# A stack of attention and feed-forward stages: part of the second stage's token work done inside the first, with shared output strips

### What is the reference?

```python
# layer 0a: sigmoid attention, 16 heads of 16, no normalising of the probabilities
x = x + concat_heads(sigmoid(q @ k.T / 4) @ v) @ Wo      # q from layernorm(x), k and v from ctx
# layer 0b: mixture of depths on xn = layernorm(x)
w = xn @ router_w + router_b                             # one number for each token
top = the 64 tokens of each batch with the highest w
# attention and feed-forward over the chosen tokens alone, weighed by w, put back in x
# layer 2a: autocorrelation attention
corr = irfft(rfft(q) * conj(rfft(k)))                    # k = ctx @ Wk; real DFT as products with a cosine/sine basis
```

### What does the change do?

In the first stage, two groups of 4 heads share one set of strips: the values of one lie in the first 16 columns of each strip and those of the other in the second, zeros in the rest, and both accumulate in one bank. The output product then sums over 2 blocks, and the bank is copied out every 8 units, no longer every 4. Tiles for a split of the probabilities that was never used are gone. GpSimd folds the four context batches in the first stage, from the copy that lies there already; VectorE norms and weighs the tokens of batches 0 to 2 there. The second stage norms and weighs batch 3 alone, loads no context, and no longer waits for the seven small loads before the weighing. The biases of the key rows come last in the spectrum's tasks, and are added after the gather. The first 4 tasks stand ahead of the turned weights in TensorE's order (9 before), 10 more ahead of the slot columns, and 4 between these and the gather. The basis no longer stays in SBUF; it is loaded in the second and again in the fifth stage.

```diff
 sigmoid_attention_stage
-        wo = st.sb("wo", [P, HG, D])
-        oT = st.sb("oT", [P, 2, HG, S])
+        wo = st.sb("wo", [P, DC, D])
+        oT = st.sb("oT", [P, 2, DC, S])
...
             tokens(3)
+            weights.sync(sp, small_in)
             sp.wait_ge(c0_ready, 1)
+            sp.wait_ge(folded, 2)
             context(2)
             sp.wait_ge(c_ready, 1)
+            sp.wait_ge(folded, 4)
             context(3)
...
             norm.pool(pool, 0)
             context(1)
+            fold(0)
+            fold(1)
             context(2)
             norm.pool(pool, 1)
             context(3)
+            fold(2)
+            fold(3)
             norm.pool(pool, 2)
             norm.pool(pool, 3)
+            for b in range(B - 1):
+                weights_norm.pool(pool, b)
...
-                    for g in range(HG):
-                        last = nc.tensor.matmul(ps[:, bank, 0:D], oT[:, b % 2, g, tile(i)], wo[:, g, :],
-                                                start=(g == 0), stop=(g == HG - 1))
+                    for c in range(DC):
+                        last = nc.tensor.matmul(ps[:, bank, 0:D], oT[:, b % 2, c, tile(i)], wo[:, c, :],
+                                                start=(c == 0), stop=(c == DC - 1))
...
-                if j == 0 and n >= TT:
-                    pe.wait_ge(rows_out, n // TT)
+                if j == 0 and g % 2 == 0 and n:
+                    pe.wait_ge(rows_out, n // (2 * TT))
...
+                    last = nc.tensor.matmul(ps[r:r + 32, AV_BANK, :], v[:, b % 2, j, g % 2 * 8 + g // 2 * 4 + head, :, :],
+                                            prob[:, n % KEPT, head, :], start=(j == 0 and g % 2 == 0),
+                                            stop=(j == TT - 1 and g % 2 == 1), tile_position=(0, r))
...
-                    last = V.tensor_copy(v[:, b % 2, js, :, 0, :], own)
+                    for t in range(2):
+                        last = V.tensor_copy(v[:, b % 2, js, 8 * t:8 * t + 8, t, :], own[:, :, 8 * t:8 * t + 8, :])
...
+            for b, start in ((0, 2 * PAIRS + 9), (1, 3 * PAIRS + 9), (2, 3 * PAIRS + 13)):
+                first, second = weights.parts(weights_norm, dve, b, b, xa_ready)
+                weighing |= {start: lambda b=b, first=first: (
+                                 dve.wait_ge(side_free, number["out", b, TT - 1] + 1), first()), start + 1: second,
+                             start + 2: lambda b=b: (dve.wait_ge(xa_ready, b + 1), weights.weigh(b, junk[:, b], weighed))}
...
-                if n >= 2 and (n - 2) % TT == TT - 1:
+                if n >= 2 and (n - 2) % (2 * TT) == 2 * TT - 1:
                     rows(n - 2)
...
 KeySpectrum
-    TASKS = [("map", 0, 0), ("bias", 0, 0)] + sum(
+    TASKS = [("map", 0, 0)] + sum(
         [[("keys", b, i) for i in range(2)] + ([("rows", b - 1, i) for i in range(2)] if b else []) for b in range(B)], []
-    ) + [("rows", B - 1, i) for i in range(2)]
-    EARLY = 9
+    ) + [("rows", B - 1, i) for i in range(2)] + [("bias", 0, 0)]
+    EARLY, LATE = 4, 14
...
+    def pool_fold(self, pool, b, ctxT, folded):
+        G = self.nc.gpsimd
+        first, second = ctxT[:, :, 0:D], ctxT[:, :, D:S]
+        G.tensor_tensor(self.cfT[:, b, :, 0:D], first, second, ALU.add).then_inc(folded, 1)
+        G.tensor_tensor(self.cfT[:, b, :, D:S], first, second, ALU.subtract).then_inc(folded, 1)
...
+class TokenWeights:
...
+    def parts(self, norm, dve, it, b, ready):
+        return norm.parts(dve, it, lambda j: self.core.x[:, b * TT + j, :], lambda j: self.xa[:, b * TT + j, 0:D], ready)
+
+    def weigh(self, b, junk, done):
+        for j in range(TT):
+            last = self.nc.vector.scalar_tensor_tensor(
+                out=junk[:, j, :], in0=self.xa[:, b * TT + j, 0:D], scalar=1.0, in1=self.rw[:], op0=ALU.mult, op1=ALU.mult,
+                accum_out=self.xa[:, b * TT + j, D:D + 1])
+        last.then_inc(done, 1)
...
 mixture_of_depths_stage, TensorE
             pe_s.done(last, "w_rows")
-            keys.tensor(pe, keys.EARLY, len(keys.TASKS))
+            keys.tensor(pe, keys.EARLY, keys.LATE)
             ve_s.wait(pe, "slots")
...
             pe_s.done(last, "slot_cols")
+            keys.tensor(pe, keys.LATE, len(keys.TASKS))
+            ve_s.wait(pe, "numbers")
             ve_s.wait(pe, "pick")
             pe.wait_ge(keys.kept, len(keys.TASKS))
...
 VectorE
+            for part in weights.parts(norm, dve, 0, B - 1, xn_ready):
+                part()
+            dve.wait_ge(xn_ready, 1)
+            weights.weigh(B - 1, junk, weighed)
...
-            for part in range(2):
-                for half in halves:
-                    half[part]()
-            dve.wait_ge(small_in, 16 * 7)
-            for b in range(B):
...
-            link(V.tensor_copy(wrow[:], ps[0:B, 0, :]))
-            ve_s.done(V.tensor_copy(work[:], ps[0:B, 0, :]), "wrow")
+            ve_s.done(V.tensor_copy(work[:], ps[0:B, 0, :]), "work")
...
 autocorrelation_stage
+            sp.dma_start(basis[:], dram["dft_basis"].rearrange("g (j p) f -> p g j f", p=P)).then_inc(w_in["basis"], 16)
             for b in range(B):
                 sp.dma_start(ctxT_back[:, b], dram["ctxT_back"][b].rearrange("(c p) s -> p c s", p=P)).then_inc(back_in[b], 16)
...
+            pe.wait_ge(w_in["basis"], 16)
             for b in range(B):
                 for r in range(TT):
                     spectrum(b, r)
```

More of the change, by code:

```diff
@@ L156, in transpose_tokens, with sigmoid_attention_stage @@
     last.then_inc(inc, 1)
-def sigmoid_attention_stage(core, split_pairs):
+def sigmoid_attention_stage(core, keys, weights):
     nc, dram, ps = core.nc, core.dram, core.ps
@@ L223, in sigmoid_attention_stage @@
         side_full, side_free = st.sem("side_full"), st.sem("side_free")
-        scores_full, prob_ready, p_hi_ready, p_lo_ready = (
-            st.sem(n) for n in ("scores_full", "prob_ready", "p_hi_ready", "p_lo_ready"))
+        scores_full, prob_ready = st.sem("scores_full"), st.sem("prob_ready")
         av_done, rows_out = st.sem("av_done"), st.sem("rows_out")
+        folded, small_in = st.sem("context_folded"), st.sem("small_in")
+        xa_ready, weighed = st.sem("xa_ready"), st.sem("tokens_weighed")
         block = st.block()
@@ L236, in _, with matrix @@
         def _(sp):
-            def weights(n):
+            def matrix(n):
                 sp.dma_start(raw[n][:], dram[f"l0x_{n}"].rearrange("(c p) n -> p c n", p=P)).then_inc(raw_in[n], 16)
@@ L247, in _ @@
             context(0)
-            weights("wk")
+            matrix("wk")
             tokens(0)
-            weights("wv")
-            weights("wq")
+            matrix("wv")
+            matrix("wq")
             sp.dma_start(lo_rows[:], dram["lo_rows"]).then_inc(lo_rows_in, 16)
@@ L355, in weigh @@
                     pe.wait_ge(v_zeroed, 1)
-                if j == 0 and n >= TT:
-                    pe.wait_ge(rows_out, n // TT)
[L358 to L369, removed]
+                if j == 0 and g % 2 == 0 and n:
+                    pe.wait_ge(rows_out, n // (2 * TT))
+                pe.wait_ge(prob_ready, 2 * n + 2)
+                for head in range(4):
+                    r = 32 * head
+                    last = nc.tensor.matmul(ps[r:r + 32, AV_BANK, :], v[:, b % 2, j, g % 2 * 8 + g // 2 * 4 + head, :, :],
+                                            prob[:, n % KEPT, head, :], start=(j == 0 and g % 2 == 0),
+                                            stop=(j == TT - 1 and g % 2 == 1), tile_position=(0, r))
                 last.then_inc(av_done, 1)
@@ L455, in rows @@
                 dve.wait_ge(av_done, n + 1)
[L456 to L463, removed]
+                V.tensor_copy(oT[:, b % 2, g // 2, :], ps[:, AV_BANK, :]).then_inc(rows_out, 1)
             dve.wait_ge(c0_hi, 1)
@@ L476, in _ @@
                 take(task)
+            dve.wait_ge(small_in, 16 * 3)
             following = {}
+            weighing = {}
+            for b, start in ((0, 2 * PAIRS + 9), (1, 3 * PAIRS + 9), (2, 3 * PAIRS + 13)):
[3 more added lines that the diff above has]
+                             start + 2: lambda b=b: (dve.wait_ge(xa_ready, b + 1), weights.weigh(b, junk[:, b], weighed))}
             for n in range(ALL + 1):
@@ L488, in _ @@
                     following.pop(n % PAIRS)()
-                if n in split_no:
-                    split(n)
+                if n in weighing:
+                    weighing[n]()
             rows(ALL - 1)
+            dve.wait_ge(weighed, B - 1)
             for task in after:
@@ L532, in begin @@
-        self.folded, self.full, self.kept = st.sem("ctx_folded"), st.sem("key_rows_full"), st.sem("key_rows_kept")
-        self.biased = st.sem("key_rows_biased")
+        self.wqT = part(DC, W).rearrange("p (c w) -> p c w", c=DC)
+        self.wkT = part(DC, D).rearrange("p (c w) -> p c w", c=DC)
+        self.basis = part(2, 2, D).rearrange("p (g j f) -> p g j f", g=2, j=2)
```

(80 more changed lines are left out.)

65 lines of the change are left out of this document (20 added, 45 removed).

### What did one profiled run look like?

How to read it: one execution, slowest core, us unless ns; L and a number is a source line. 1 busy time by engine, 2 the same in 40 slices (tenths; PEclk the granted TensorE clock), 3 DMA queues, 4 the chain that set the end, 5 groups by cost and what they waited for, 6 DMA issues and landing times. The chain is left out here.

```text
span 1889.8 us, 30403 instructions
## 1 busy us (share of the span) xinstructions
PE 1583.3 (84%) x10566; PEld 1053.1 (56%) x10566; DVE 1037.6 (55%) x2711; ACT 846.0 (45%) x1756; POOL 529.7 (28%) x570
## 2 busy tenths in 40 slices
PE   5999787873657768984999999999999954999994
PEld 2233366652335546762457556656746634888883
DVE  6543375457685463346784585377366455444443
ACT  2667424122731111323774577277367512555551
POOL 2000120001231043534074047008405405333321
PEclk8999887787878888995999999999999976999997
DMA  3000220021024024765033013004202214677775
GB/s 128 1 1 1 62 76 12 1 90 46 1 103 147 25 75 141 249 214 185 1 119 105 1 61 141 24 1 143 94 1 84 72 49 154 230 233 233 233 226 167
DMA packets 90831, 185.62 MB, mean 98 GB/s; under 512 B 10672, under 2 KB 56368, under 8 KB 90360
## 3 DMA queue, kind: packets, MB, share of 16 engines
q1 hardware_dynamic: 73176, 125.59, 20.4%
q0 software_dynamic: 17536, 58.51, 9.0%
HBM read 145.74 MB, written 44.40 MB: 101 GB/s over the span
## 5 line engine op out<-in xcount | busy, mean ns | idle before, releaser
L3458 ACT ACTIVATE l3x_prob<-l3x_biased,l3x_neg_max 128x512 f32<-128x512 f32 x256 | 183.8, 721 | 39.4 <-DVE l3x_neg_max L3554 36.0
L3554 DVE CUSTOM_DVE_ANT_0 l3x_biased<-ps,l3x_mask 128x512 f32<-128x512 f32 x256 | 173.4, 681 | 14.2 <-PE ps L3332 7.4
L2913 PE MATMUL ps<-l3f_x_hi,l3f_w 128*128 128x256 f16 x1012 | 171.1, 274 | 3.8 <-DVE l3f_x_lo L3040 2.4
L402 ACT ACTIVATE l0x_prob<-ps 128x1024 f32<-128x1024 f32 x128 | 122.5, 1028 | 80.2 <-PE ps L347 80.2
L3342 PE MATMUL ps<-ident,l3x_prob 128*128 128x128 f32 x1024 | 143.6, 284 | 1.4 <-ACT l3x_prob L3458 1.4
L2913 PE MATMUL ps<-l3f_x_lo,l3f_w 128*128 128x256 f16 x506 | 138.7, 274 | 0.0
L3467 ACT ACTIVATE l3x_probT<-ps 128x512 f32<-128x512 f32 x192 | 112.2, 586 | 43.2 <-PE ps L3342 43.1
L3358 PE MATMUL ps<-l3x_probT,l3x_v 128*64 128x256 f32 x1024 | 124.6, 385 | 5.0 <-ACT l3x_probT L3467 5.0
L3342 PEld LDWEIGHTS ps<-ident,l3x_prob 128*128 128x128 f32 x1024 | 112.7, 143 | 28.2 <-issue 22.2
L3029 DVE TENSOR_TENSOR l3f_h<-l3f_silu,ps 128x256 f32<-128x256 f32 x115 | 48.3, 421 | 140.5 <-ACT l3f_silu L2978 140.4
L2913 PEld LDWEIGHTS ps<-l3f_x_hi,l3f_w 128*128 128x128 f16 x1012 | 99.4, 98 | 18.7 <-issue 4.4
(11 more groups left out here) (623 smaller groups left out, 3589.4 us busy)
## 6 DMA issues: line engine op xcount, KB each, us to landing
l3f_w<-l3f_parts SPq DMA_DIRECT2D x23, 1408.0 KB, 6.6
l3f_w<-l3f_parts SPq DMA_DIRECT2D x23, 768.0 KB, 6.4
l3x_raw<-in_l3f_weights POOLq DMA_DIRECT2D x32, 544.0 KB, 3.9
l3f_parts<-l3x_raw_parts POOLq DMA_DIRECT2D x32, 544.0 KB, 3.2
l2f_w<-in_l2f_w SPq DMA_DIRECT2D x46, 256.0 KB, 3.2
xs_rows<-in_blank_rows SPq DMA_DIRECT2D x1, 5934.0 KB, 25.1
l2f_xs<-xs_rows SPq DMA_DIRECT2D x23, 258.0 KB, 3.2
l2f_y_in<-y_rows SPq DMA_DIRECT2D x8, 512.0 KB, 7.8
```

Of the source, the lines that this page charges most:

```text
L402: nc.scalar.activation(prob[:, n % KEPT, 2 * h:2 * h + 2, :], ps[:, bank:bank + 2, :], ACT.Sigmoid, scale=0.25).then_inc(prob_ready, 1)
L2913: last = nc.tensor.matmul(ps[:, f % RING, g * N:(g + 1) * N], w13[:, i, part, c * 2 * F + at:c * 2 * F + at + P], x[:, i, c, :], start=(n ...
L3458: nc.scalar.activation(prob[:, unit % 4, :], biased[:, unit % 4, :], ACT.Exp, scale=-1.0, bias=neg_max[:, u // 4, u % 4:u % 4 + 1], accum_ ...
L3554: V.tensor_tensor_reduce(out=biased[:, unit % 4, :], in0=ps[:, u % 3, :], in1=mask[:, u % 8 // 2, :], scale=-1.0, scalar=3.0e38, op0=ALU.a ...
```

### What were the times without the change?

| | us |
|---|---|
| median of 3 timed runs | 1890.4 (1888.66 to 1891.0) |
| the profiled execution's own time | 1891.6 |
| its span | 1889.8 |
| PE busy | 1583.3 (84%) |
| DVE busy | 1037.6 (55%) |
| ACT busy | 846.0 (45%) |
| POOL busy | 529.7 (28%) |
| mean granted TensorE clock | 0.909 |

### What did the forecast say?

TensorE was taken to bound the first stage's output-product units, and VectorE's late weights the second stage, with TensorE bounding it afterwards. Sum: 1890.4 - 15 - 12 + 1 = 1864 us, range 1856 to 1873, 8 times in 10.

### What happened to the run time?

Faster: a run takes 1.4% less time than it did.

| | before | after |
|---|---|---|
| median, us | 1890.7 (4 runs, 1888.66 to 1891.71) | 1864.01 (4 runs, 1862.29 to 1870.54) |
| ratio to before | | 0.9859, 95% interval 0.984 to 0.9878 |
| span of the profiled execution, us | 1889.8 | 1863.1 |

Measured again beside other runs of the kernel before (1893.14 us, 7 runs), the changed kernel took 1870.05 us: ratio 0.988, interval 0.9863 to 0.9896. The gain is thus 23 to 27 us. Both medians lie in the forecast range.

A forecast was written before the change was run, and what follows sets the result against it.

The forecast's parts named there:

- 15 us less in the first stage: First stage: shorter output products and closing matmuls, fewer bank copies, less 1 us for a slower opening; 15 us less.
- 12 less in the second: Second stage: gather starts at 266 to 267 us against 276.1 and takes 7.5 us, not 9.7; 12 us less.
- TensorE would take over as the limit: Second stage: the spectrum does not fit ahead of the gather, so TensorE bounds its start, at 266 to 267 us.
- 37 us from the map to the gather: Second stage, TensorE: 16 tasks of 1.8 us, map, bias and turns add to about 37 us from 229.5.
- VectorE's weights: Second stage: with one batch left to norm and weigh, VectorE would be ready after some 7 us, before 27.
- The norming's price: Second stage: VectorE's norming and weighing, cut to a quarter, would take some 7 us instead of 27 after the barrier.
- The cost of the folds in the opening: First stage's opening: the folds on GpSimd may slow it by 1 us.
- A unit with an output product: First stage, TensorE: such a unit falls from 3.46 to 2.5 us; twelve units give 11.5 us.
- The 1 us for fewer copies of the bank: First stage: copying the output products' bank out less often may give 1 us.
- The norming in the output units: First stage: VectorE's added normings, about 5 us a batch, fall into its idle time.
- The strongest way to a slower kernel: GpSimd stretches VectorE, normings hold the output products' bank, the second stage gains nothing: 1895 us; chance of slower 0.03.
- The second basis load: Fifth stage: the basis load stands ahead of that stage's context loads; 1 us more.

### Why the time came out as forecast, and which steps were off

The forecast was 1864 us, from 15 us less in the first stage, 12 less in the second and 1 more in the fifth. Measured were 1864.0 and, in a second set, 1870.05 beside 1893.1 for the kernel before. By the first pair of traces the stages gave 13.3, 12.5 and -0.4 us, and 1.3 us came from stages that the change does not touch.

**The main cause** is two separate savings of like size on two different critical paths.

- *Half the output products in TensorE's busiest units.* With the shared strips alone the kernel took 1880.35 us beside 1893.48, 13.1 us less, all of it in the first stage (224.9 to 211.4 us). The rows account for it: twelve units of 3.46 us became 2.60 us, 10.3 us, and the closing products 7.14 became 3.69, 3.5 us; of these 13.8 us the changed kernel gave back 0.5 by the first output product (105.0 us before, 105.5 after), and 2.2 in its second trace (107.2), where the stage is 11.6 us shorter and not 13.3.
- *The head of the second stage.* The gather starts 41.4 us after the barrier and not 51.2, and takes 7.25 us and not 9.73. Before, it waited for VectorE: norming and weighing of four batches, then the choice of the highest. Now it waits for TensorE, whose 18 spectrum tasks run up to it without a pause for VectorE. With the weights turned ahead of three tasks more, the highest eight started 6.7 us sooner than in the changed kernel's first trace, and the gather at 41.1 us, no sooner. By difference, this part is worth 10.0 us of the whole time (23.1 less 13.1).

**The forecast that TensorE would take over as the limit** held: 266 to 267 us was named, 41 to 42 us after the barrier, against 41.4 in one trace of the changed kernel and 39.1 in the other. That the first number fits so well is partly luck. The forecast gave TensorE 37 us from the map to the gather, with 1.8 us a task and no term for a slow start; the tasks take 1.74 us (3.48 for two), and the whole takes 35.3 us at the full clock. In the first trace the 24 matmuls behind the map took 2.2 us more, for part of them ran at the lower clock, and that made 37.5. VectorE's weights were put at 7 us after the barrier and came at 9.0, which cost nothing, as TensorE turned them only at 15.9. The highest eight began 13 us sooner, and only 10 of these reached the gather.

**The norming's price was only part of VectorE's delay.** The forecast charged the late start of the choice to norming and weighing. With all four batches normed in the second stage but the folds kept in the first, the highest eight started at 24.1 us, not 30.5. Of those 6.4 us, 3.9 came from GpSimd's folds lengthening VectorE's operations beside them, and 1.3 from a wait: GpSimd computes the inverse deviations that the norming needs, and had them behind two folds. The first normings ran 0.5 us longer without the folds; the remaining 1.7 us are copies and fills that the changed kernel makes later or not on VectorE, and a quicker turn. The timeline of the kernel before, VectorE and GpSimd together (start, duration):

```profile
232.51 3.25 POOL L137 TENSOR_TENSOR l0f_rstd<-l0f_var,neg_half 128x8 f32<-128x8 f32 x2
...
234.26 4.58 DVE L130 TENSOR_SCALAR l0f_xa<-x_sb,l0f_mv,l0f_rstd 128x256 f32<-128x256 f32 x8 [1.29 <-POOL l0f_rstd L137]
...
246.78 0.42 DVE L929 SCALAR_TENSOR_TENSOR l0f_junk<-l0f_xa,l0f_rw 128x256 f32<-128x256 f32 x1
247.02 1.30 POOL L562 TENSOR_TENSOR l0f_prob<-l0f_prob 128x512 f32<-128x512 f32 x1 [8.65 <-DMA l0f_prob<-in_ctxT]
...
247.12 1.48 DVE L929 SCALAR_TENSOR_TENSOR l0f_junk<-l0f_xa,l0f_rw 128x256 f32<-128x256 f32 x1
...
248.29 1.44 POOL L563 TENSOR_TENSOR l0f_prob<-l0f_prob 128x512 f32<-128x512 f32 x1
...
248.54 1.47 DVE L929 SCALAR_TENSOR_TENSOR l0f_junk<-l0f_xa,l0f_rw 128x256 f32<-128x256 f32 x1
...
250.05 1.12 DVE L935 COPY l0f_xa<-l0f_number 128x16 f32<-128x16 f32 x1
```

The weighing of one tile, 0.42 us alone, takes 1.48 and 1.47 beside a fold, and a copy of 16 columns 1.12 where it takes 0.18 in the changed kernel; with the addition of the bias behind them (1.12 against 0.24) that makes 3.9 us. The Trainium skill, "SBUF — State Buffer", section "Who interferes with whom", states that a VectorE instruction with two SBUF inputs contends with a GpSimd instruction that reads SBUF, and that one with at most one SBUF input outside the two-port modes does not. The trace agrees with the first on the weighing, and with the second on the casts out of PSUM, which keep their 0.69 us beside the same folds in the opening of the changed kernel. The copy and the addition have one SBUF tensor as input and were lengthened all the same; no run here shows whether they ran in such a mode.

**The cost of the folds in the opening was mis-sized.** It was put at 1 us. With the shared strips but no folds there, the first output product came at 105.3 us in both traces; in the five traces with the folds it came at 105.5, 105.7, 107.2, 108.1 and 108.1, so the cost was 0.2 to 2.8 us. VectorE's norming of batch 0 and the split of a weight matrix behind it took 5.1 to 5.2 us together in the three traces without folds, and 6.1 to 8.0 us in the five with them. How much goes with the moment at which GpSimd starts on the second batch's context. In the changed kernel's first trace, and in the kernel that turns the weights sooner, whose opening has the same program:

```profile
11.91 3.98 DVE L130 TENSOR_SCALAR l0x_xn<-x_sb,l0x_mv,l0x_rstd 128x256 f32<-128x256 f32 x4 [0.94 <-POOL l0x_rstd L137]
12.32 1.22 POOL L282 CAST l0x_c_parts<-l0x_ctxT 128x1024 f16<-128x1024 f32 x1 [0.44 <-DMA l0x_ctxT<-in_ctxT]
```

```profile
11.67 1.03 POOL L282 CAST l0x_c_parts<-l0x_ctxT 128x1024 f16<-128x1024 f32 x1
11.73 5.88 DVE L130 TENSOR_SCALAR l0x_xn<-x_sb,l0x_mv,l0x_rstd 128x256 f32<-128x256 f32 x4 [0.94 <-POOL l0x_rstd L137]
```

Where GpSimd waited for the context's load until 12.3 or 12.4 us (two traces), its first fold came as the norming ended, and the norming took 3.98 us; where it started at 11.9, one fold fell beside the norming, 4.94 us; at 11.7 (two traces) two folds did, 5.88 us. Without folds, a start at 11.7 gave 3.97. No run moved that load alone, and the first score does not follow the norming alone (36.2 and 37.4 us behind the same 6.1), so the rest of the spread stays open. With the folds and loads put back in the second stage the kernel took 1870.13 us, 23.4 us less than the kernel before, and the changed one 23.1 less in its second set: the 1.7 to 3.2 us that moving them saves in the second stage is about what the opening can lose.

**Smaller terms of the first stage.** A unit with an output product was put at 2.5 us, 11.5 us for the twelve; it is 2.60, with 1.06 us between the product's start and the next, which makes 10.3. The 1 us for fewer copies of the bank did not come: TensorE's idle time ahead of the weighted values went from 3.0 to 2.9 us, 2.5 of it for VectorE's copy in both. These 2.2 us, less the half microsecond that the opening cost less than forecast in the first trace, are the 1.7 us by which the first stage fell short of 15.

**The norming in the output units** cost nothing, as forecast: the output products follow each other 2.60 us apart beside it, and from the first of them to the end of the stage it is 106.1 us with it and 106.1 without. The strongest way to a slower kernel (1895 us) had the normings holding the products' bank and GpSimd stretching VectorE. The first did not come; the second did, in the opening, and cost at most 2.8 us.

**The second basis load** was put at 1 us. The fifth stage went from 86.9 to 87.3 us. In the later runs it was 87.8 to 89.1 us with the load, and 88.4 with the strips alone, which keeps the basis in SBUF. The load's cost is thus below what these traces can tell apart.

**Which part of the move matters** depends on the order of TensorE's program. With the norming put back, the kernel took 1878.28 us in the new order of tasks, since TensorE idled 8.93 us ahead of the turned weights with 14 tasks to come, and 1873.62 in the old one. The new order costs time without early weights; whether it pays with them is not shown, as no run had early weights in the old order.

The two halves of the moved work also overlap. With the strips alone the gather started 51.4 us after the barrier. With the folds and loads moved as well, the norming left where it was and the old order of tasks, it started at 44.3; with the norming moved and the folds left, at 43.5; with both, at 41.4 and 39.1. Against the kernel before, these kernels took 13.1, 19.5, 23.4 and 23.1 us less. Either half brings 7 to 8 us at the gather, and the other then adds only 2 to 5. The small parts of the change (biases last, copies later, fewer waits for loads) are in the last three of these kernels alike and were not tried apart.

### What carries over to other kernels?

When two chains meet at one instruction, find how far the second stands behind the first before shortening the first: a choice that began 13 us sooner gave 10 us at the gather, and a further 6.7 gave none. On an engine that works in program order, the place of a wait among independent work is part of the change: putting the norming back cost 8 us with the new order of tasks, and 3.6 when the order was put back with it. Blocks that are half zeros in a contraction cost full matmuls: an output product over four of them took 1.9 us, over two filled ones 1.06. Filling both halves saved 13 us here, and it is read straight from the repeat time of the units that carry them.

### What did the runs show of the hardware that was not expected?

- How much GpSimd's tensor operations lengthen VectorE's differs between executions: the same four operations of batch 0's norming took 3.98, 4.94 and 5.88 us in traces of kernels with the same opening. It went with GpSimd's start on the second batch's context, at 12.32, 11.87 and 11.67 us: a start some half a microsecond sooner went with 1.9 us more on VectorE.
- Whether a run of matmuls begins at the lower clock differs between executions of the same program: the 24 matmuls behind the map took 7.72 us in one trace and 5.48 in the other. The granted clock over these stretches was 0.70 and 1.00, after a map at 0.50 (1.2 GHz) in both.
- The six stages behind the second, of which the change touches only the fifth and by one load, read 1510.3 and 1514.4 us in two traces of one kernel, most of it in the fourth stage (108.3 and 110.5 us). A difference of 3 us in the whole kernel is therefore better read from the stages.
